# A graph layer's prologue laid out on 128 partitions with its statistics a group ahead, and a reordered last pass

**Trace summary.** One profiled execution on the slowest core, in us unless ns is written; L12 is line 12 of the kernel. 1 busy time (PEld: TensorE's weight loads), 2 busy tenths in 40 slices (PEclk: granted clock), 3 DMA queues, 4 the chain that ended last, 5 costly groups with the idle time before them and its releaser, 6 DMA issues.

```text
span 1127.9 us, 16787 instructions
## 1 busy us (share of the span) xinstructions
PE 876.3 (78%) x4809; PEld 702.7 (62%) x4809; DVE 799.7 (71%) x2543; ACT 482.3 (43%) x717; POOL 817.6 (72%) x886
## 2 busy tenths in 40 slices
PE   3604788888788888788788788888888878878787
PEld 3603676666676666676666676676666666766565
DVE  7764786776786776776777777677677677677584
ACT  4835443543443443443453353353353353354330
POOL 5557777777777777777777777777777777777771
PEclk8556899889889889889889988988998998989989
DMA  9885557557556556556656656656655755656641
GB/s 232 243 235 158 151 160 200 156 157 199 160 158 189 166 157 186 173 153 182 178 156 176 184 155 166 194 154 167 192 155 159 200 154 161 198 157 167 190 117 47
DMA packets 174645, 193.00 MB, mean 171 GB/s; under 512 B 124212, under 2 KB 139631, under 8 KB 174120
## 3 DMA queue, kind: packets, MB, share of 16 engines
q0 software_dynamic: 39888, 109.82, 35.4%
q1 hardware_dynamic: 133788, 82.58, 26.3%
q10 hardware_dynamic: 944, 0.30, 0.1%
HBM read 179.55 MB, written 13.09 MB: 171 GB/s over the span
## 4 chain that ended last, share of the span: by engine, by line
POOL 68%; issue 23%; PE 3%; DMA 2%; DVE 2%; SPq 1%; ACT 1%; POOLq 0%; ACTq 0%; DVEq 0%
POOL gathered_rows L903 68%; PE acc L945 2%; DMA x_all<-in_x 1%; DMA ae_bc<-in_A 1%; SPq L269 1%; PE z_ps L982 0%; DVE stats L551 0%; DMA node_table<-gathered_rows 0%; ACT gathered_rows L435 0%; SPq L250 0%; DVE low L536 0%; DMA gathered_rows<-node_table,index 0%; POOLq L61 0%; POOLq L900 0%; DVE junk L503 0%
## 5 line engine op out<-in xcount | busy, mean ns | idle before, releaser
L903 POOL DMA_INDIRECT gathered_rows<-node_table,index x831 | 787.7, 948 | 267.3 <-issue 253.0
L945 PE MATMUL acc<-gathered_rows,wts 128*128 128x257 f32 x2758 | 727.6, 421 | 131.8 <-DVE wts L1185 118.7
L945 PEld LDWEIGHTS acc<-gathered_rows,wts 128*128 128x128 f32 x2758 | 568.7, 212 | 245.5 <-DVE wts L1185 130.1
L1185 DVE TENSOR_SCALAR wts<-held_ps,rel,ex 128x128 f32<-128x128 f32 x1340 | 431.5, 399 | 13.8 <-ACT ex L1087 13.7
L1076 ACT ACTIVATE apart<-dst_bc,id_now 128x2176 bf16<-128x2176 int16 x147 | 184.2, 1315 | 11.7 <-DMA dst_wide<-in_dst 8.6
L1081 ACT ACTIVATE is_dst<-apart,one_col 128x2176 bf16<-128x2176 bf16 x147 | 184.2, 1315 | 2.1
L1087 ACT ACTIVATE ex<-below 128x17 f32<-128x17 f32 x50 | 10.9, 218 | 314.6 <-DVE below L1249 279.5
L1218 DVE TENSOR_TENSOR r<-gathered_rows,ee 128x17 f32<-128x17 f32 (+2 forms) x50 | 9.1, 183 | 174.9 <-DMA gathered_rows<-node_table,index 174.9
L1097 ACT ACTIVATE agg<-acc,den 128x256 f32<-128x256 f32 x48 | 22.8, 474 | 241.4 <-DVE den L1197 241.4
L1162 DVE TENSOR_REDUCE ee<-ef_a 128x17 f32<-128x1088 f32 x49 | 62.0, 1266 | 0.0
L1150 DVE TENSOR_TENSOR ef_a<-ef,held_ps 128x1088 f32<-128x1088 f32 x49 | 62.0, 1265 | 0.0
(11 more groups left out here) (124 smaller groups left out, 435.4 us busy)
## 6 DMA issues: line engine op xcount, KB each, us to landing
dst_bc<-dst_pad SPq DMA_DIRECT2D x49, 544.0 KB
ef<-in_edge_attr SPq DMA_DIRECT2D x48, 544.0 KB
gathered_rows<-node_table,index POOLq DMA_INDIRECT x831
x_now<-in_x SPq DMA_DIRECT2D x48, 128.0 KB, 5.0
out<-o SPq DMA_DIRECT2D x48, 128.0 KB
x_all<-in_x SPq DMA_DIRECT2D x10, 560.0 KB
node_table<-gathered_rows SPq DMA_DIRECT2D x4, 1128.8 KB
node_table<-gathered_rows SPq DMA_DIRECT2D x2, 564.4 KB
```

The costliest lines, as they stand in the source:

```text
L903: pool.indirect_dma_start(out=rows[:, s, j, :], **on_row(table, index[:, s, j:j + 1])).then_inc(done, 16)
L945: mm = nc.tensor.matmul(acc[:, w.c % 2, 0:F + 1], wts[:, n, :], rows[0:CH, chunk // G % UNROLL, chunk % G, 0:F + 1], start=(n == first), s ...
L1185: ins = nc.vector.tensor_scalar(wts[:, n, :], ids[:, at:at + WN], rel[:, h, b:b + 1], ex[:, h, b:b + 1], ALU.is_equal, ALU.mult)
```

**Timings so far.**

| what | value |
|---|---|
| time, median of 3 runs | 1127.35 us (1126.38 to 1129.16) |
| profiled execution, its own time | 1129.68 us |
| its span | 1127.9 us |
| mean granted TensorE clock | 0.876 |
| busy: GpSimd / TensorE / VectorE / ScalarE | 817.6 / 876.3 / 799.7 / 482.3 us |
| GpSimd issuing 831 gathers | 787.7 us, 948 ns each, 253.0 us of "issue" idle before them |
| first gather issues at / last one is done at | 63.56 / 1104.22 us |

**Computes.**

```python
h = jnp.maximum(_layernorm(x, axis=-1), 0.0)
z = h @ W.T                                   # W 256x256
logits = z[src] @ a_src + z[dst] @ a_dst + e_feat @ a_e   # A split into a_src, a_dst (256 each), a_e (64)
e = leaky_relu(logits, 0.2)
m = segment_max(e, dst); ex = exp(e - m[dst]); denom = segment_sum(ex, dst)
out = x + segment_sum((ex / denom[dst])[:, None] * z[src], dst)
```

**Modification.** The prologue's layout goes from 125 partitions x 50 rows to 128 x 48 with a rest of 106 rows in a 49th column, so that a load or store of a group is one DMA in place of two (112 and 13 partitions). W and a_col are loaded by SyncE's queue behind the first group; ae_bc goes late. All loads of x come ahead of the edge lists, whose blocks are now contiguous 5,120-byte pieces in place of ten of 512 bytes. SyncE no longer waits for the small pad stores ahead of the table stores. VectorE measures group k+1 between the dependent steps of group k's statistics, and its dot products, the edge checks and the roots come in another order; GpSimd and TensorE follow the new order of the edge lists. In the last passes the sums of TensorE come ahead of the attention's transposes, and in `again` the logits r and their transpose come first. The branch that isn't taken is adapted to the layout (not shown).

```diff
-    NS = TN // NT
+    QN = 128
+    TALL = N // QN
+    TQ = TALL + 1
+    REST = N - QN * TALL
+    REST_P = REST // 16 * 16
+    NS = -(-TQ // NT)
+    in_group = [min(NT, TQ - NT * k) for k in range(NS)]
+    assert NS == 5
...
+    src_rows = src[0:E - LAST_E].rearrange("(c b p) -> c b p", b=10, p=CH)
+    dst_rows = dst[0:E - LAST_E].rearrange("(c b p) -> c b p", b=10, p=CH)
     RB_P = RB // 16 * 16
...
+            x_tiles = x[0:QN * TALL, :].rearrange("(p t) f -> p t f", p=QN)
+            table_tiles = table[0:QN * TALL, :].rearrange("(p t) f -> p t f", p=QN)
+            rest_parts = ((0, REST_P), (REST_P, REST - REST_P))
...
-                            done = x_in[k][j]
-                            for p, n in ((0, FRONT_P), (FRONT_P, PN - FRONT_P)):
-                                sp.dma_start(x_all[p:p + n, t:t + GRP, :], x_tiles[p:p + n, t:t + GRP, :]).then_inc(done, 16)
+                            upto = min(t + GRP, TALL)
+                            sp.dma_start(x_all[:, t:upto, :], x_tiles[:, t:upto, :]).then_inc(x_in[k][j], 16)
+                            if t + GRP > TALL:
+                                sp.wait_ge(last_x_set, 1)
+                                for p, n in rest_parts:
+                                    at = QN * TALL + p
+                                    sp.dma_start(x_all[p:p + n, TALL, :], x[at:at + n, :]).then_inc(x_in[k][j], 16)
...
-                        for p, n in ((0, FRONT_P), (FRONT_P, PN - FRONT_P)):
-                            sp.dma_start(table_tiles[p:p + n, t:upto, :], hs[p:p + n, t:upto, :]).then_inc(table_out, 16)
+                        sp.dma_start(table_tiles[:, t:min(upto, TALL), :], hs[:, t:min(upto, TALL), :]).then_inc(table_out, 16)
+                        if upto > TALL:
+                            for p, n in rest_parts:
+                                at = QN * TALL + p
+                                sp.dma_start(table[at:at + n, :], hs[p:p + n, TALL, :]).then_inc(table_out, 16)
...
                     load(0)
+                    sp.dma_start(w_sb[:], W.rearrange("(c p) i -> p c i", p=128)).then_inc(weights_in, 16)
+                    sp.dma_start(a_col[:], A[0, 0:2 * F].rearrange("(c p) -> p c", p=128), allow_slow_non_contiguous=True).then_inc(weights_in, 16)
...
-                    load(1)
-                    sp.wait_ge(weights_in, 48)
-                    load(2)
-                    for s, ends in ((0, src_rows), (1, dst_rows)):
+                    for k in range(1, NS):
+                        load(k)
+                    for s, ends in ((1, dst_rows), (0, src_rows)):
                         for p, n in ((0, RB_P), (RB_P, RB - RB_P)):
                             sp.dma_start(listed[p:p + n, s], ends[p:p + n]).then_inc(rows_in[s], 16)
-                    for k in range(3, NS):
-                        load(k)
+                    sp.dma_start(ae_bc[:], A[0, 2 * F:2 * F + FE].partition_broadcast(CH)).then_inc(ae_in, 16)
...
+                    sp.wait_ge(line16_made, 1)
+                    sp.dma_start(line_of(dst16_pad[CH:CH + E]), line16[:]).then_inc(line16_out, 16)
...
-                    sp.wait_ge(pads_out, 32)
-                    sp.wait_ge(line16_made, 1)
-                    sp.dma_start(line_of(dst16_pad[CH:CH + E]), line16[:]).then_inc(line16_out, 16)
...
-                    for j in (GRP, NT):
-                        sp.wait_ge(dots_made, ON_DVE * (NS - 1) + j)
-                        store(NT * (NS - 1) + j - GRP, NT * (NS - 1) + j)
+                    for j, upto in ((0, GRP), (GRP, in_group[NS - 1])):
+                        sp.wait_ge(dots_made, ON_DVE * (NS - 1) + upto)
+                        store(NT * (NS - 1) + j, NT * (NS - 1) + upto)
+                    sp.wait_ge(pads_out, 32)
...
                     dots(0)
-                    cast(0)
                     dots(1)
                     cast(1)
-                    for k in range(2, NS - 1):
+                    dots(2)
+                    cast(0)
+                    for k in range(3, NS - 1):
                         dots(k)
...
-                    pe.wait_ge(weights_in, 48)
-
...
+                    pe.wait_ge(weights_in, 32)
+
...
                         turn(k, 0)
+                        if k.c == 0:
+                            sum_uv()
                         turn(k, 1)
+                        if k.c == 0:
+                            pe.wait_ge(uv_kept, 1)
                         dots(k, 0)
                         dots(k, 1)
+                        if k.c == 0:
+                            turn_w()
 
                     for k in range(NS):
                         if k == 2:
-                            turn_rows(0, 0, turned_rows[0])
-                        if k == 3:
                             pe.wait_ge(wt_kept, 1)
                             turn_rows(1, 0, turned_rows[1])
                             turn_rows(1, 1, turned_rows[2])
-                        if k == 4:
-                            pe.wait_ge(src_kept, 1)
-                            turn_rows(0, 1, turned_rows[0])
+                        if k == 3:
+                            turn_rows(0, 0, turned_rows[0])
+                            pe.wait_ge(rows_kept, 2)
+                            turn_rows(0, 1, turned_rows[1])
                         if k + 1 < NS:
...
-                    act.dma_start(w_sb[:], W.rearrange("(c p) i -> p c i", p=128)).then_inc(weights_in, 16)
-                    act.dma_start(a_col[:], A[0, 0:2 * F].rearrange("(c p) -> p c", p=128), allow_slow_non_contiguous=True).then_inc(weights_in, 16)
-                    act.dma_start(ae_bc[:], A[0, 2 * F:2 * F + FE].partition_broadcast(CH)).then_inc(weights_in, 16)
...
                             if j == 4 and k.c:
                                 keep_dots(k.plus(-1))
-                            if j == 7 and k.c == 0:
+                            if j == (7 if k.c < 2 else 5) and k.c + 1 < NS:
                                 root(k.plus(1))
...
                         one(Step(k))
+                    keep_src(0)
                     keep_src(1)
+                    act.wait_ge(src_kept, 2)
+                    for n in range(2):
+                        nc.scalar.copy(index[:, n, :], src_all[:, G * n:G * n + G]).then_inc(index_made, 1)
+                    act.wait_ge(ae_in, 16)
...
+                    def measure(k, j):
+
+                        if k >= NS or j >= in_group[k]:
+                            return
+                        if j % GRP == 0:
+                            dve.wait_ge(x_in[k][j // GRP], 48 if NT * k + j + GRP > TALL else 16)
+                        nc.vector.bn_stats(stats[:, k % 2, j, :], x_all[:, NT * k + j, :]).then_inc(stat_done, 1)
+
+                    def spread(k, ahead):
+
+                        total = nt[f"sum{k}"]
+                        mean_e, sq_e = (stats[:, k % 2, :, m] for m in (1, 2))
                         mean_o, sq_o = (odd[:, :, m] for m in range(2))
+                        dve.wait_ge(stat_done, NT * k + in_group[k])
+                        nc.vector.tensor_copy(odd, stats[:, k % 2, :, 4:6]).then_inc(sums_linked, 1)
+                        measure(ahead, 0)
...
-                    spread(Step(0))
-                    roots(Step(0))
+                    for j in range(NT):
+                        measure(0, j)
+                    spread(0, NS)
+                    roots(0, NS)
+                    for j in range(NT):
+                        measure(1, j)
+                    spread(1, 2)
+                    roots(1, 2)
                     dve.wait_ge(uv_summed, 1)
                     nc.vector.tensor_copy(uv_col[:].rearrange("p f s -> p (f s)"), uv_ps).then_inc(uv_kept, 1)
-                    spread(Step(1))
+                    for j in range(ON_DVE):
+                        dot(0, j)
                     dve.wait_ge(wt_turned, 1)
                     nc.vector.tensor_copy(WT[:].rearrange("p a f -> p (a f)"), wt_ps[:]).then_inc(wt_kept, 1)
-                    roots(Step(1))
-                    for k in range(NS):
-                        if k + 2 < NS:
-                            spread(Step(k + 2))
-                        for j in range(NT if k + 1 == NS else ON_DVE):
-                            dot(k, j)
-                        if k + 2 == NS:
-                            edges()
-                        if k + 2 < NS:
-                            roots(Step(k + 2))
+                    spread(2, 3)
+                    roots(2, 3)
+                    for j in range(ON_DVE):
+                        dot(1, j)
+                    spread(3, 4)
+                    roots(3, 4)
+                    spread(4, NS)
+                    edges()
+                    for j in range(ON_DVE):
+                        dot(2, j)
+                    roots(4, NS)
+                    for j in range(ON_DVE):
+                        dot(3, j)
+                    for j in range(in_group[4]):
```

(160 more changed lines are left out.)

117 lines of the change are left out of this document (51 added, 66 removed).

**Estimate beforehand.** GpSimd's unchanged gather loop issues without a pause, so its start, set by the prologue's DMA, and the 24 us after it can move: 1127.35 - 6.0 (earlier start) - 0.3 (last passes) = 1121.0 us, range 1117 to 1125.

**Outcome.** Run time went down by 0.69%.

The kernel after the change takes 1120.08 us (median of 4 runs, 1119.58 to 1120.95), beside 1127.51 us for the kernel before: a ratio of 0.9931, with a 95% interval of 0.992 to 0.9943, so 7.4 us less. The first gather issues 7.44 us earlier, at 56.12 us in place of 63.56 us.

What follows compares the result with a forecast made beforehand.

Steps and rivals of the forecast that it cites:

- the start of the gathers: End of the prologue: GpSimd's gather loop would start about 57.5 us in place of 63.56 us, minus 6 us.
- The loop of gathers is left alone: GpSimd's gathers, 1.25 us each without a pause, stay unchanged; only the loop's start and the 24 us after it can move.
- SyncE's wait for the pad stores makes the hole in the transfers: Prologue, between loads and stores: SyncE's in-order wait delays the first table store to 37.09 us; dropping it saves about 3.5 us.
- Full partitions and longer pieces: Prologue loads: even rows on 128 partitions and 5 KB edge-list pieces give back perhaps 1 us of loading.
- VectorE's last dot product comes near 50 us: Prologue: statistics a group ahead and earlier roots end it near 50 us, stores run without the dip, worth 1 to 1.5 us.
- The reordered last passes: After the last gather: bringing TensorE's transpose forward reorders nearly gapless work without removing it, counted as minus 0.3 us.

**Why the forecast of 1121.0 us held, and which of its terms didn't.**

The time was forecast at 1121.0 us and measured at 1120.08 us, and the start of the gathers at 57.5 us and measured at 56.12 us. The direction, the place (the prologue, which is what runs ahead of the first gather) and the size were right, but the sum came out by terms that don't stand as they were put: one term of 3.5 us was worth nothing, two others were worth far more than their price, and that these errors cancelled is luck.

- *The loop of gathers is left alone, so what counts is when it starts.* Right: GpSimd's 831 gathers took 1040.66 us before and 1039.35 us after, and the first one came 7.44 us earlier, against 7.4 us between the medians.
- *SyncE's wait for the pad stores makes the hole in the transfers, and dropping it gives 3.5 us.* This is the step that failed. With that one line moved, the kernel before took 1128.54 us (ratio 1.0004, 0.9994 to 1.0013). The hole at 35 us was filled and others opened later, because the last store waits for VectorE's last dot product, which started at 57.6 us before and at 58.3 us with the line moved: SyncE's wait wasn't on the path. The faster kernel even has a longer hole, of 7 us, at another place. To put the wait back into the kernel after wasn't tried; in its trace the pad stores have landed at 29.7 us, and the store that the rest queues behind leaves at 43.45 us, for VectorE's sake.
- *Full partitions and longer pieces give back perhaps 1 us of loading.* The term that was mis-sized. Transfers rose from 257 to 414 GB/s between 10.5 and 19 us, and all of x was in SBUF some 11 us earlier. With the DMAs cut into 112, 13 and 3 partitions again, and all else as after, x came when it did before, and the kernel took 1130.1 us, 10.0 us more. Its first gather came 10.6 us later: for 6.4 us of this VectorE's last dot product is late, behind x, and the rest lies behind that dot product, where the last stores ran at 270 GB/s in place of 357. With 112 and 16 it took 1125.4 us, 5.3 us more; with two DMAs cut by rows, each over all 128 partitions, 1121.4 us at 395 GB/s. What counts is that a DMA spans all partitions; why, no run shows.
- *VectorE's last dot product comes near 50 us in place of 57.6 us, by the statistics a group ahead, worth 1 to 1.5 us.* The end was right (it started at 49.04 us and took 0.42), but it needed both parts, and the price was too low. With VectorE's old order of statistics and the fast loads the first gather came 5.7 us later than after the change, since VectorE came to the edge checks at 42.02 us in place of 36.27 us, and the kernel took 1127.2 us, about the time before the change. With the new order and slow loads the last dot product started at 52.8 us (112 and 16 partitions) or 55.5 us (112, 13 and 3).
- *The reordered last passes give 0.3 us.* Neither confirmed nor refuted: with the old last passes put back, the stretch behind the last gather took 22.48 us in place of 22.43 us, and the time was 1120.4 us beside 1120.1 us, less apart than the runs of one kernel.

So the main cause of the 7.4 us is a pair: each DMA spans all 128 partitions (414 GB/s and not about 250), so that x is in SBUF some 11 us earlier and the last stores run at 357 GB/s and not at 270, and VectorE, with its statistics a group ahead, turns the earlier x into an earlier last dot product, 49.04 us in place of 57.6 us. Neither gives the gain alone. With the new order and DMAs of 112 and 16 partitions the kernel was 2.6 us faster than before the change (ratio 0.9972), with 112, 13 and 3 partitions it was 0.2% slower; with full DMAs and VectorE's old order it took the same time as before within the noise (ratio 0.9992), although its first gather came 1.74 us earlier. The losses of 10.0 or 5.3 us and of 7.1 us are no shares that add up to the gain; of the 7.1 us, 5.7 are the later start, and the rest lies behind the last gather and isn't explained by VectorE's order.

The Trainium skill has a rule for the first part. Its page "SBUF — State Buffer", section "Can I just issue two DMAs to hit both halves?", says that a transfer reaches all 16 DMA ports of SBUF only if it spans all 128 partitions, and that two transfers on parts of them don't make up for it. "DMA: Bandwidth & Descriptors", section "The descriptor swizzle", adds that in a transfer of 128 partitions each engine writes a port of its own. By the first rule two cuts by partitions are slow and two cuts by rows aren't, and the traces agree: 270 and 395 GB/s. But the table of ports in the first page's section "Door 1: The DMA port swizzle" gives partitions 0 to 111 a share in all 16 ports, so counting ports can't be the whole reason. That the engines of a 112-partition transfer meet at ports is not seen in a trace either: the profile shows only engines that are as busy and move less. The cause behind the lower rate stays open.

What bounds the start now seems to be VectorE's order: group 2's dot products come behind the edge checks, at 42.28 us, and the DMA engines stand idle from about 37 to 43.75 us before 3.8 MB of stores, which fill the time up to the first gather. To move these dot products ahead of the checks wasn't tried.

**What to carry to other kernels.**

In these runs loads that were cut by partitions, into 112 and 16, ran a third slower than loads that spanned all 128. Lay the data out so that every DMA of a bandwidth-bound stretch spans all 128, take the rest in small DMAs of its own, and split along the free dimension if it must be split. A hole in the DMA view is worth what the chain of waits says and not its length; follow the last store back to what it waited for before a wait ahead of the hole is given a price. And two changes that feed each other should be undone one at a time: here each, undone alone, took back most of the gain or more than all of it, and the losses add up to more than the gain.

**What the runs showed of the hardware.**

The granted clock of TensorE went with the length of the last passes, whatever their order. The windows view of before, then of after: the 40 us up to the end of the last gather, and the rest (columns: length, busy time and instructions of PE, PEld, DVE, ACT, POOL, the granted clock, DMA share, GB/s).

```profile
1064.22:1104.22 40.00, 33.19 (x173) 25.39 (x171) 27.29 (x88) 9.82 (x14) 30.43 (x32) 0.83 0.50 141
1104.22:1127.90 23.68, 17.07 (x77) 13.24 (x77) 9.69 (x38) 1.91 (x6) 0.00 (x1) 0.95 0.10 27
```

```profile
1055.47:1095.47 40.00, 31.23 (x184) 24.87 (x185) 26.74 (x87) 10.45 (x16) 30.41 (x32) 0.96 0.52 147
1095.47:1117.90 22.43, 15.89 (x71) 11.87 (x70) 9.86 (x40) 1.91 (x6) 0.00 (x1) 0.96 0.10 29
```

In the eight profiles of this study, a mean of 0.83 to 0.87 in these 40 us (a mix of the levels of 1.2 and 2.4 GHz) went with 23.7 to 24.4 us behind the last gather in three of them, and 0.91 to 0.96 with 22.4 to 22.5 us in five, among them both orders of the last passes. Where the clock was lower, TensorE entered the last passes with more work left: 77 to 80 matmul instructions stand in the last stretch of the three, 71 or 72 in that of the five. Why the clock was lower in the three isn't shown, nor that it alone made the difference; but with both orders of the last passes on either side, the 1.25 us between two single profiles can't be put down to the change.
